# Causal attention: the reciprocal of a pair's row sums, from the end of its slot to the head of the next slot

## The edit

VectorE's `inverses(g, p)` leaves the end of slot p. It is called as `inverses(g - 1, ...)` ahead of the next slot's maxima, and for the very last pair at the head of the drain.

```diff
             def slot(s, u, p, first, last):
                 g = s * PAIRS + p
+                if p > 0 or not first:
+                    inverses(g - 1, (p - 1) % PAIRS)
                 maxima(g, p)
...
                 if p > 1 or not first:
                     take_turned(g - 2, p - 2)
-                inverses(g, p)
                 if p == 7 and not first:
                     logits(s - 1)
 
             def drain(s, u):
                 g = (s + 1) * PAIRS
+                inverses(g - 1, PAIRS - 1)
                 take_turned(g - 2, PAIRS - 2)
```

## The program it belongs to

```python
q = jnp.einsum('ntc,hdc->nhtd', x, w_q)
k = jnp.einsum('ntc,hdc->nhtd', x, w_k)
v = jnp.einsum('ntc,hdc->nhtd', x, w_v)
a = jnp.einsum('nhtd,nhsd->nhts', q, k) * scale
a = jnp.where(causal[None, None, :, :], -jnp.inf, a)
a = jax.nn.softmax(a, axis=3)
y = jnp.einsum('nhts,nhsd->nthd', a, v).reshape(n, t, -1)
return y @ w_o
```

## Baseline

| what | before |
|---|---|
| median of 3 runs | 2403.53 us (2403.34 to 2406.86) |
| the profiled execution, its own time | 2412.41 us |
| span of its trace | 2410.6 us |
| TensorE busy | 2067.5 us (86%) |
| VectorE busy | 1291.0 us (54%) |
| ScalarE busy | 1119.0 us (46%) |
| GpSimd busy | 878.7 us (36%) |
| first and last start of a reciprocal of this stage | 1291.5 and 1937.2 us |

### One profiled run, no edit

How to read it: one execution, slowest core, us unless ns; L and a number is a source line. 1 busy time by engine, 2 the same in 40 slices (tenths; PEclk the granted TensorE clock), 3 DMA queues, 4 the chain that set the end, 5 groups by cost and what they waited for, 6 DMA issues and landing times. The chain is left out here.

```text
span 2410.6 us, 44364 instructions
## 1 busy us (share of the span) xinstructions
PE 2067.5 (86%) x13218; PEld 1460.1 (61%) x13218; DVE 1291.0 (54%) x3483; ACT 1119.0 (46%) x3511; POOL 878.7 (36%) x1227
## 2 busy tenths in 40 slices
PE   4665888888896888888897998989898989999997
PEld 3553555555533555555444666666666769898987
DVE  4774666666433666666333555555555545444444
ACT  2542556656532665665524555555555534211111
POOL 0001444444201444444305656666666620000150
PEclk8775999999997999999997999999999989999999
DMA  3000000000000000000001000000000000000000
GB/s 105 24 26 22 1 1 0 0 0 0 5 0 11 1 1 0 0 0 0 1 0 72 1 1 0 0 0 0 0 0 0 1 1 1 1 5 5 4 4 17
DMA packets 15281, 18.80 MB, mean 8 GB/s; under 512 B 1760, under 2 KB 13408, under 8 KB 14688
## 3 DMA queue, kind: packets, MB, share of 16 engines
q1 hardware_dynamic: 15200, 17.80, 2.3%
HBM read 15.70 MB, written 2.10 MB: 7 GB/s over the span
## 5 line engine op out<-in xcount | busy, mean ns | idle before, releaser
L540 POOL TENSOR_TENSOR b_rot<-b_k_unit,b_tables 128x512 f32<-128x512 f32 x64 | 81.8, 1278 | 381.7 <-DVE b_k_unit L905 242.6
L619 PE MATMUL banks<-ident,b_rot 128*128 128x128 f32 x1024 | 148.8, 293 | 64.0 <-DVE b_rot L910 37.5
L1642 PEld LDWEIGHTS banks<-d_w,d_hid 128*128 128x128 f32 x1536 | 177.9, 192 | 3.3
L1642 PE MATMUL banks<-d_w,d_hid 128*128 128x128 f32 x1536 | 178.2, 275 | 0.0
L619 PEld LDWEIGHTS banks<-ident,b_rot 128*128 128x128 f32 x1024 | 118.2, 148 | 95.9 <-issue 55.6
L795 ACT ACTIVATE b_prob<-banks,b_neg,b_q_scale 128x128 f32<-128x128 f32 x256 | 115.9, 453 | 120.8 <-DVE b_neg L941 120.8
L1689 ACT ACTIVATE d_hid<-banks 128x512 f32<-128x512 f32 x96 | 57.2, 598 | 232.6 <-PE banks L1575 232.2
L1432 DVE TENSOR_REDUCE c_neg<-banks 128x1 f32<-128x128 f32 x256 | 73.3, 286 | 149.9 <-PE banks L1189 149.8
L610 PE MATMUL banks<-b_wqkv,b_h 128*128 x256 | 127.3, 622 | 14.6 <-POOL b_h L535 8.4
L1443 DVE COPY c_prob_t<-banks 128x384 f32<-128x384 f32 x128 | 70.7, 553 | 123.3 <-PE banks L1196 122.7
L797 ACT ACTIVATE b_prob<-banks,b_neg,b_q_scale 128x192 f32<-128x192 f32 x256 | 128.9, 503 | 0.0
(11 more groups left out here) (287 smaller groups left out, 5614.6 us busy)
## 6 DMA issues: line engine op xcount, KB each, us to landing
d_w<-in_d_w SPq DMA_DIRECT2D x2, 2048.0 KB, 10.1
x_fea<-in_x_fea SPq DMA_DIRECT2D x16, 128.0 KB, 2.2
x_tok<-in_x SPq DMA_DIRECT2D x16, 128.0 KB, 2.2
b_wqkv<-in_b_wqkv SPq DMA_DIRECT2D x1, 1536.0 KB, 8.3
d_w<-in_c_w SPq DMA_DIRECT2D x1, 1536.0 KB, 11.6
out_x<-b_wo SPq DMA_DIRECT2D x4, 256.0 KB, 2.3
out_x<-a_wkv SPq DMA_DIRECT2D x4, 256.0 KB, 2.3
b_w<-in_b_w SPq DMA_DIRECT2D x2, 341.0 KB, 3.6
```

The source lines that it names most:

```text
L540: nc.gpsimd.tensor_tensor(by_head(rot_k[j][:, 0, :]), by_head(k_unit[:, :]), table(l, 2, j), ALU.mult)
L619: last = mm(bank(b)[:, c * P:(c + 1) * P], src[:, w, c * P:(c + 1) * P], M.ident[:, :], is_transpose=True, start=(w == 0), stop=(w == 1))
L1642: last = mm(bank(4 + e % 2)[:, t * P:(t + 1) * P], hid[e % 2][:, k, t * P:(t + 1) * P], M.d_w2[:, e, k, :], start=(k == 0), stop=(k == KF ...
```

## Expected

The prediction took TensorE to bound the causal stage. Waits for z of 4.9 us, some 0.4 for the drain and an estimated 1 for the branch gave 2403.5 + 6.3 = 2409.8 us, range 2404.5 to 2416.

## On the chip

New time over old: 1.011, so slower.

| what | before | after |
|---|---|---|
| median of 4 runs | 2403.44 us (2401.73 to 2406.86) | 2430.75 us (2427.6 to 2432.56) |
| ratio, 95% interval | | 1.011 (1.0096 to 1.0125) |
| profiled execution, its own time | 2412.41 us | 2427.6 us |
| span of its trace | 2410.6 us | 2425.7 us |
| first to last turn of z on TensorE | 597.0 us | 615.3 us |

The change costs 27.3 us. The profiled execution of before was 9.0 us above the median of its runs, so the two traces differ by only 15.1 us; they are used stretch by stretch. The last two rows of the table are worked out from the starts of TensorE's turns of z (1271.4 to 1868.4 us before, 1270.3 to 1885.6 us after): the stretch that holds most of the stage is 18.3 us longer, and the rest is not. A turn of z is TensorE's transpose of the next sequence's z, once a sequence.

What follows compares the result with a forecast made beforehand.

Steps and rivals of the forecast that it cites:

- Only slot 7 and the loop's edges change, slots 0 to 6 do not: VectorE's order in the causal stage: the reciprocal starts later only behind slot 7's logits copy or the loop branch; elsewhere nothing moves.
- The path runs from the late reciprocal through GpSimd's normalising, two stores and z to TensorE: Slot 7 into slot 0: GpSimd waits for pair 7's reciprocal, then works without a break; TensorE's turn waits 1.15 us.
- The reciprocal slips by 0.38 us, 13 times, 4.9 us: Pair 7's reciprocal, behind the logits copy, slips 0.29 to 0.46 us, about 0.38; 13 waits for z make 4.9 us.
- The loop's branch adds an estimated 1 us: At the loop's edge, every second sequence, the branch now comes ahead of the reciprocal: an estimated 1 us.
- The drain adds 0.4 us: In the drain after the last slot, the change was to add some 0.4 us.
- The slip goes straight into the path, and the sum is the waits, the drain and the branch: At TensorE's wait for z, the slip counts in full; with drain and branch 6.3 us, and nothing removed against it.

## Afterwards

### Why the prediction was wrong

The main cause of the 27.3 us: the reciprocal of a sequence's last pair comes later, GpSimd's z comes later by as much, and TensorE, which already waited about 1.15 us to turn (transpose) z, waits 1.67 or 2.08 us. This wait adds 9.6 us in the trace. Behind the longer wait TensorE's granted clock fell, in 6 of 13 sequences of the trace, to half of full. By the times of whole runs that is the larger part: with TensorE given other work inside the wait, and z as late as the change makes it, the changed kernel took 2413.85 us in place of 2430.75, so 17 of the 27 us came back.

Point by point, the prediction against the measurements:

- *Only slot 7 and the loop's edges change, slots 0 to 6 do not.* Right. From the second sequence on, these reciprocals start 0.44 to 0.47 us behind the copy of the turned probabilities in both traces. With z taken ahead of the last pair's normalising, so that it no longer hangs on the reciprocal, the change made no difference: 2385.91 us with it and 2387.06 without.
- *The path runs from the late reciprocal through GpSimd's normalising, two stores and z to TensorE.* Right: with z taken off this path the loss was gone, and on it TensorE's wait for z grew from 14.6 to 24.2 us.
- *The reciprocal slips by 0.38 us, 13 times, 4.9 us.* Right for the order alone, too small for the change. In the kernel before, with the logits copy put first and nothing else moved, the wait for z grew by 5.0 us in all. At the head of the next slot the reciprocal came 0.25 us behind the logits copy in place of 0.10, and z was 0.5 us late; why the head of a slot costs these 0.15 us is open.
- *The loop's branch adds an estimated 1 us.* Too small, and the estimate named no row: at the loop's edge the reciprocal came 0.69 us behind the logits copy, and z was 0.9 to 1.1 us late in six sequences. Together the waits cost 9.6 us where 5.9 had been reckoned.
- *The drain adds 0.4 us.* Not seen. With z off the path, the stage's last reciprocal came 1.3 us later with the change than without, and the stretch from the last turn of z to the end was 535.4 and 535.3 us.
- *The slip goes straight into the path, and the sum is the waits, the drain and the branch.* This is the step that failed. The sum priced a longer wait by its length alone and put at nothing what follows it. Work behind the wait got slower: one group of eight matmuls took 1.55 us inside a fall and 0.87 without, and a fall cost some 1.5 us, more than the 0.5 to 1 us by which the wait ahead of it had grown.

The falls came only behind longer waits, but the length alone does not say which. At 1.15 us a sequence there was none in 13. At 1.5 us, with only the logits copy put first, there were 3 in 13. In the changed kernel there were 6 in 13: 4 behind its 7 waits of 1.67 us and only 2 behind its 6 of 2.08. With only the reciprocals at the loop's edge moved, so 2.1 us at every second sequence and 1.15 at the others, there were 5 behind the 6 long waits and none behind the 7 short ones. What decides between two waits of one length stays open. In the Trainium skill, "TensorE: Matmul & The Clock Gate", section "What's actually happening", the throttled rate is the default and activity releases it, with two states, 1.2 and 2.4 GHz. The trace agrees: the granted clock was 1.00 before and after a fall, and 0.50 inside one.

How the 27.3 us divide, as far as traces show: 9.6 us of waits, 8.7 us of falls in the stretch of the z turns, and 4.8 us behind the last turn of z, which took 540.1 us here but 535.3 us in the run with the wait filled. In the ten microseconds that begin 70 us behind that turn, the granted clock was 0.67 here and 1.00 there. The profiled execution also lay 3.2 us under the median of its kernel. These make 26.3 us. The part behind the last turn of z stays open: the profiled execution of before had a low clock there too (0.55) and took 542.2 us, so it isn't shown that the change brings it. With only the reciprocals at the loop's edge moved, that stretch was of the same kind (540.6 us). It is no accident of one execution that the clock differs, though: the mean granted clock of a whole execution was 0.943 to 0.947 in all four of the changed kernel, 0.950 to 0.955 in the 18 of the kernel before that ran beside the experiments (0.948 in its profiled one), and 0.952 to 0.955 with the wait filled.

### What to carry to other kernels

Before an operation is moved "to the same place", look for the few slots in which something stands between the old place and the new: a copy that waits, a loop's edge; and follow the other engine that takes its result to the wait where TensorE stands. Where TensorE already idles, price a longer idle by the granted clock behind it as well as by its length, and give it work there or take the wait away. Here the cheapest cure was to take z ahead of the normalising: it turned a loss of 1.1% into a gain of 0.85%, and without the change it gave 0.8%.

### What the runs showed of the hardware

- On VectorE the reciprocal started 0.10 us behind the logits copy in the same slot, 0.25 us at the head of the next slot, and 0.69 us across the loop's edge, where the trace shows 0.51 to 0.56 us in which the engine waited for nothing that it records. Branch, head of the loop and the reciprocal's two waits come together there, and no row shows the branch by itself. In the Trainium skill, "Advanced Engine Details and Errata", section "Control Flow Timing", a compare-and-branch is about 108 ns. The 0.51 to 0.56 us measured here are some five times that.
- A wait of TensorE that grew by 0.4 to 1 us, from 1.15 us, was enough for the granted clock to fall to half behind some of them. Six products whose results are thrown away, 1.46 us inside the wait, kept it at full in 13 of 13.
